# First staging step moved ahead of the gate projection, and half of a softmax moved to Pool, in a gated-delta transformer block

### What is the reference?

```python
x = layernorm(x + attn(x))         # short conv, 3 delta-rule updates a token, gated output
x = layernorm(x + xattn(x, ctx))   # 16 heads of 16, 77 keys, temperature from a small net
x = layernorm(x + ffn(x))          # 256 -> 1024 -> 256
# attn: q, k, v = silu(conv4(x @ W)); k, q normalised; beta = 2 sigmoid(x @ Wb)
#   for each token:  S *= exp(g);  for i in range(3): S += beta_i * k_i (v_i - k_i S);  o = q S
#   out = (rmsnorm(o) * rms_weight * silu(x @ Wg)) @ Wo
# xattn: scores = q k / 4; features = (mean, mean of max, mean variance of softmax(scores))
#   t = exp(clip(mlp(features)));  out = softmax(q k / (2 t)) @ v @ Wo
# ffn: h = x W1 + b1;  a = relu(h + coef * sin(theta + 0.1 h));  out = a W2 + b2
```

### What was edited?

Step -3 of batch b+1 is run by `between(b)`, on all four engines, ahead of the gate projection; the loop body starts with step -2. On PE the second feed-forward product is put inside that step, between the two halves of the key products (`mid`); on DVE the last layer norm, and on Pool its root, are put inside it too. ScalarE stages the keys of chunk 0 in the middle of the feed-forward. To allow it, convolution taps and the next x move from `x_both` to `state_all`, the tiles of the tail are laid out anew, and PSUM banks are given out anew. The beta sums go to bank 3 and are copied by ScalarE. Apart from that, the second token tile's subtraction, multiplication by the temperature and division go from DVE to Pool.

```diff
-        at = [x_both, 0]
-        tap = lay([(POOL_TILES, T)] * (CONV - 1), at)
-        x_new, = lay([(TT, D)], at)
+        tap = lay([(POOL_TILES, T)] * (CONV - 1), [state_all, 0])
+        x_new, = lay([(TT, D)], [state_all, 3 * H * P])
...
-        rnd = desk[:, 5120:5120 + FT * T].rearrange("p (f t) -> p f t", t=T)
+        rnd, = lay([(2, T)], [state_all, 3 * H * P + TT * D])
...
+        FIRST_STEP, LATER_STEPS = (-SLOTS,), range(1 - SLOTS, CH)
+        GATE_BANKS = (4, 3, 6, 7)
+        SEG_BANKS = (5, 4, 6, 7)
# Pool
                     if stage:
+                        if c == -SLOTS and mid:
+                            mid()
                         first_power(q)
...
+            def tail_scores(b):
+                pool.wait_ge(s["stat_v"], 2 * b + 2)
+                pool.tensor_tensor(qk[:, half(1), :], qk[:, half(1), :], stat[:, 0, half(1)].unsqueeze(2).to_broadcast([P, XH, SK]),
+                                   ALU.subtract).then_inc(s["d_p"], 1)
+            def tail_weights(b):
+                pool.wait_ge(s["it_v"], b + 1)
+                pool.tensor_tensor(qk[:, half(1), :], qk[:, half(1), :], inv_t[:].unsqueeze(2).to_broadcast([P, XH, SK]), ALU.mult).then_inc(s["d2_p"], 1)
+                pool.wait_ge(s["rinv_v"], 2 * b + 2)
+                pool.tensor_tensor(ex[:, half(1), :], ex[:, half(1), :], r_1[:, half(1)].unsqueeze(2).to_broadcast([P, XH, SK]), ALU.mult).then_inc(s["exn_p"], 1)
...
+                    chunks(b + 1, FIRST_STEP, lambda: norm_root(b, 2))
# ScalarE
             def decays(b):
-                act.wait_ge(s["gsum_ps"], b + 1)
+                act.wait_ge(s["norm_ps"], (CH + 1) * b + 1)
...
+                A(beta_s[:], bank[3][0:L, 4 * CH * H:5 * CH * H], ACT.Copy).then_inc(s["beta_s_a"], 1)
...
                 evacuate(0)
                 evacuate(1)
+                if more:
+                    stage_kq(b + 1, 0)
                 sine(0)
...
                 decays(b + 1)
-                stage_kq(b + 1, 0)
+                act.wait_ge(s["x2b_p"], 2 * b + 2)
+                chunks(b + 1, FIRST_STEP)
                 part(b + 1, EARLY)
# TensorE
                     if stage:
+                        if c == -SLOTS and mid:
+                            mid()
                         dots(q, 1)
...
-                pe.wait_ge(s["beta_s_v"], b + 1)
-                pe.wait_ge(s["eseg_a"], 4 * b + 4)
-                pe.wait_ge(s["gsum_a"], 2 * b + 2)
-                pe.wait_ge(s["wt_p"], b + 1)
-                for c in range(-3, CH):
+                for c in steps:
+                    if c == -SLOTS:
+                        pe.wait_ge(s["eseg_a"], 4 * b + 1)
+                        if mid:
+                            pe.wait_ge(s["hid_a"], 4 * b)
+                    if c == -1:
+                        pe.wait_ge(s["raw_a"], PARTS * BANKS * b + PARTS * BANKS)
+                        pe.wait_ge(s["wt_p"], b + 1)
                     step(c)
...
                 decays(b + 1)
-                tail_ffn_out(b, more)
+                chunks(b + 1, FIRST_STEP, lambda: tail_ffn_out(b, more))
                 part(b + 1, EARLY)
-                finish(b + 1)
# VectorE
                     if stage:
+                        if c == -SLOTS and mid:
+                            mid()
                         turned(q)
...
-                for t in range(TT):
-                    v.tensor_tensor(qk[:, half(t), :], qk[:, half(t), :], inv_t[:].unsqueeze(2).to_broadcast([P, XH, SK]), ALU.mult).then_inc(s["d2_v"], 1)
+                v.tensor_tensor(qk[:, half(0), :], qk[:, half(0), :], inv_t[:].unsqueeze(2).to_broadcast([P, XH, SK]), ALU.mult).then_inc(s["d2_v"], 1)
...
                 if more:
-                    decays(b + 1)
                     finish(b + 1)
+                    chunks(b + 1, FIRST_STEP, lambda: tail_last(b))
+                else:
+                    tail_last(b)
```

More of the change, by code:

```diff
@@ L166, in build @@
         at = [space, 0]
-        x1, x1b, x2, x2b, yln = lay([(TT, D)] * 5, at)
-        x1T, x2T = lay([(KC, T)] * 2, at)
-        qTx, kTx = lay([(XG, T), (XG, SK + 1)], at)
+        x1, x1b, x2 = lay([(TT, D)] * 3, at)
+        x1T, qTx = lay([(KC, T), (XG, T)], at)
         aoT = qTx
+        x2T, = lay([(KC, T)], at)
+        at = [space, 3 * H * P + H * L]
+        kTx, = lay([(XG, SK + 1)], at)
         vx, = lay([(D + DK,)], at, SK)
         ctxT, = lay([(KC, SK)], at)
+        x2b, yln = lay([(TT, D)] * 2, [space, 4 * H * P + H * L])
         x3 = sb("x3", [P, TT, D])
@@ L322, in part, with chunks @@
                 pool.tensor_tensor(o, o, tap[1], ALU.add).then_inc(s["add_p"], 1)
-            def chunks(b):
+            def chunks(b, steps, mid=None):
                 def squares(q):
@@ L335, in decays @@
                         pool.wait_ge(s["x_v"], 2 * (CH * b + q))
+                    else:
+                        pool.wait_ge(s["eseg_a"], 4 * b + 4)
+                        one = ones[0:BLK, 0:BLK].unsqueeze(1).to_broadcast([BLK, H, BLK])
+                        pool.tensor_tensor(wt[0:BLK, 0], one, one, ALU.subtract).then_inc(s["wt_p"], 1)
                     es = e_seg[:, H * q:H * q + H, :]
@@ L442, in between @@
                     start(b + 1)
-                    for n in range(EARLY - 1):
+                    part(b + 1, 0)
+                    part(b + 1, 1)
+                tail_scores(b)
+                if more:
+                    part(b + 1, 2)
+                tail_weights(b)
+                if more:
+                    for n in range(3, EARLY - 1):
                         part(b + 1, n)
@@ L447, in between @@
                     part(b + 1, EARLY - 1)
-                norm_root(b, 2)
+                    chunks(b + 1, FIRST_STEP, lambda: norm_root(b, 2))
+                else:
+                    norm_root(b, 2)
             start(0)
@@ L452, in _ @@
                 part(0, n)
+            chunks(0, FIRST_STEP)
             with pool.Fori(0, BATCHES - 1) as b:
-                chunks(b)
+                chunks(b, LATER_STEPS)
                 between(b, True)
-            chunks(BATCHES - 1)
+            chunks(BATCHES - 1, LATER_STEPS)
             between(BATCHES - 1, False)
@@ L485, in part @@
                     if not first(b):
-                        act.wait_ge(s["act_v"], 4 * b)
+                        act.wait_ge(s["x3_ps"], 2 * b)
                     for q in range(BANKS):
                         act.wait_ge(s["proj_ps"], PARTS * BANKS * b + BANKS * n + q + 1)
-                        A(gate[:, 2 * q:2 * q + 2, :], bank[4 + q][:].rearrange("p (j t) -> p j t", t=T), ACT.Silu).then_inc(s["raw_a"], 1)
+                        A(gate[:, 2 * q:2 * q + 2, :], bank[GATE_BANKS[q]][:].rearrange("p (j t) -> p j t", t=T), ACT.Silu).then_inc(s["raw_a"], 1)
                 else:
@@ L514, in decays @@
             def decays(b):
-                act.wait_ge(s["gsum_ps"], b + 1)
+                act.wait_ge(s["norm_ps"], (CH + 1) * b + 1)
                 A(e_in[:].rearrange("p a c -> p (a c)"), bank[3][:, 0:2 * CH * H], ACT.Exp).then_inc(s["gsum_a"], 1)
                 A(e_out[:], bank[3][0:L, 2 * CH * H:3 * CH * H], ACT.Exp).then_inc(s["gsum_a"], 1)
+                A(beta_s[:], bank[3][0:L, 4 * CH * H:5 * CH * H], ACT.Copy).then_inc(s["beta_s_a"], 1)
                 for q in range(4):
                     act.wait_ge(s["eseg_ps"], 4 * b + q + 1)
-                    A(e_seg[:, 16 * q:16 * q + 16, :].rearrange("s c t -> s (c t)"), bank[4 + q][0:L, :], ACT.Exp).then_inc(s["eseg_a"], 1)
+                    A(e_seg[:, 16 * q:16 * q + 16, :].rearrange("s c t -> s (c t)"), bank[SEG_BANKS[q]][0:L, :], ACT.Exp).then_inc(s["eseg_a"], 1)
             def stage_kq(b, q, parts=range(NHH + 1)):
@@ L531, in stage_kq, with chunks @@
                       ACT.Silu).then_inc(s["silu_a"], 1)
-            def chunks(b):
+            def chunks(b, steps):
                 def stage_v(k):
@@ L662, in step @@
                         first_turned(q)
[L664 to L667, removed]
+                for c in steps:
+                    if c == 1 - SLOTS:
+                        act.wait_ge(s["conv_v"], (PARTS - 1) * b + PARTS)
+                        act.wait_ge(s["add_p"], ADDS * (PARTS - 1) * (b + 1))
+                        stage_v(0)
                     step(c)
@@ L685, in tail_scores @@
                 for t in range(TT):
-                    act.wait_ge(s["d_v"], 2 * b + t + 1)
+                    act.wait_ge(s[("d_v", "d_p")[t]], b + 1)
                     A(ex[:, half(t), :], qk[:, half(t), :], ACT.Exp, scale=DK ** -0.5).then_inc(s["e1_a"], 1)
@@ L701, in tail_weights @@
                 for t in range(TT):
-                    act.wait_ge(s["d2_v"], 2 * b + t + 1)
+                    act.wait_ge(s[("d2_v", "d2_p")[t]], b + 1)
                     A(ex[:, half(t), :], qk[:, half(t), :], ACT.Exp).then_inc(s["e2_a"], 1)
@@ L713, in tail_x2, with tail_ffn @@
```

(77 more changed lines are left out.)

21 lines of the change are left out of this document (9 added, 12 removed).

### What does the profiler show before the change?

One profiled execution on the slowest core, in us unless ns is written; L12 is line 12 of the kernel. 1 busy time (PEld: TensorE's weight loads), 2 busy tenths in 40 slices (PEclk: granted clock), 3 DMA queues, 4 the chain that ended last, 5 costly groups with the idle time before them and its releaser, 6 DMA issues.

```text
span 4912.2 us, 168825 instructions
## 1 busy us (share of the span) xinstructions
PE 4223.9 (86%) x67680; PEld 3636.1 (74%) x67680; DVE 3362.9 (68%) x9446; ACT 2804.1 (57%) x7524; POOL 2066.6 (42%) x2135
## 2 busy tenths in 40 slices
PE   6988979889798887988879888898888988889896
PEld 5877768677687776877768777687776867778685
DVE  5776767757677576776757767567675676756774
ACT  4655646556465564665646555465555655556563
POOL 3634435353353533525334353343533436244360
PEclk8998979889798897988979888798887988889888
DMA  3010110201102011020110201102011020110100
GB/s 114 12 64 25 39 57 12 72 16 39 57 12 72 16 41 56 14 70 17 47 49 15 73 13 47 49 14 80 6 47 49 14 83 3 47 50 23 65 4 20
DMA packets 42316, 197.17 MB, mean 40 GB/s; under 512 B 5744, under 2 KB 20352, under 8 KB 20864
## 3 DMA queue, kind: packets, MB, share of 16 engines
q1 hardware_dynamic: 37120, 181.31, 11.0%
q10 hardware_dynamic: 4352, 4.20, 0.3%
HBM read 181.29 MB, written 4.19 MB: 38 GB/s over the span
## 4 chain that ended last, share of the span: by engine, by line
PE 63%; issue 17%; DVE 8%; ACT 6%; POOL 5%; DMA 0%; SPq 0%; POOLq 0%; DVEq 0%; ACTq 0%
PE bank L838 11%; PE bank L922 6%; PE bank L1015 5%; PE bank L1023 5%; PE bank L1062 4%; PE bank L956 4%; PE bank L1044 3%; PE bank L1054 2%; PE bank L874 2%; PE bank L1035 2%; PE bank L904 2%; PE bank L995 2%; ACT x_both L509 2%; DVE co L1362 1%; PE bank L998 1%
## 5 line engine op out<-in xcount | busy, mean ns | idle before, releaser
L838 PE MATMUL bank<-xT,w_part 128*128 128x256 f32 x4096 | 1021.2, 411 | 58.0 <-DVE co L1362 55.5
L838 PEld LDWEIGHTS bank<-xT,w_part 128*128 128x128 f32 x4096 | 842.4, 208 | 208.5 <-DVE co L1362 70.2
L1362 DVE SCALAR_TENSOR_TENSOR co<-bank,conv_w,co 128x253 f32<-128x253 f32 (+2 forms) x2016 | 796.5, 470 | 47.3 <-ACT co L497 47.2
L497 ACT ACTIVATE co<-bank,conv_w 128x256 f32<-128x256 f32 x896 | 366.1, 483 | 476.9 <-PE bank L838 476.5
L318 POOL TENSOR_TENSOR x_both<-x_both 128x512 f32<-128x512 f32 x112 | 142.1, 1269 | 842.9 <-ACT x_both L509 842.9
L956 PE MATMUL bank<-desk 32*32 32x64 f16 (+1 forms) x15360 | 278.5, 192 | 159.5 <-POOL desk L347 57.2
L565 ACT ACTIVATE desk<-bank 96x256 f16<-96x256 f32 x512 | 193.5, 378 | 383.1 <-PE bank L956 380.9
L922 PE MATMUL bank<-space 128*96 128x128 f32 x1536 | 276.6, 338 | 119.6 <-issue 78.1
L956 PEld LDWEIGHTS bank<-desk 32*32 32x32 f16 x15360 | 201.5, 96 | 238.4 <-issue 208.8
L1450 DVE STREAM_TRANSPOSE desk<-desk 96x256 f16<-96x256 f16 x512 | 223.2, 436 | 182.7 <-ACT desk L565 175.7
L922 PEld LDWEIGHTS bank<-space 128*96 128x96 f32 x1536 | 233.7, 208 | 134.7 <-issue 89.6
(11 more groups left out here) (247 smaller groups left out, 10469.3 us busy)
## 6 DMA issues: line engine op xcount, KB each, us to landing
w_part<-in_w_parts SPq DMA_DIRECT2D x160, 1024.0 KB, 4.9
x_both<-in_x SPq DMA_DIRECT2D x16, 256.0 KB, 2.8
x_tok<-in_x SPq DMA_DIRECT2D x16, 256.0 KB, 2.8
out_x<-x ACTq DMA_DIRECT2D x16, 256.0 KB, 2.5
ctx_sb<-in_ctx SPq DMA_DIRECT2D x16, 77.0 KB
w_o<-in_w_o SPq DMA_DIRECT2D x1, 1024.0 KB, 4.9
xwq<-in_xwq SPq DMA_DIRECT2D x1, 512.0 KB, 6.0
xwk<-in_xwk SPq DMA_DIRECT2D x1, 512.0 KB, 6.5
```

What stands on the lines that cost most here:

```text
L497: ins = A(co[:, i, :], src[:, j, :], ACT.Copy, scale=conv_w[:, i, CONV - 1:CONV])
L838: ins = MM(bank[4 + q][:, T * j:T * j + T], w_part[e][:, k, o:o + DH], xT[:, k, :], start=(k == 0), stop=(k == KC - 1))
L1362: v.scalar_tensor_tensor(o, src[:, j, 0:T - late_by], conv_w[:, tile, k:k + 1], o, ALU.mult, ALU.add).then_inc(s["tap_v"], 1)
```

### How long did it take before?

| | |
|---|---|
| time, median of 3 | 4916.47 us (4914.99 to 4925.26) |
| profiled execution, its time and span | 4914.0 us, 4912.2 us |
| PE busy | 4223.9 us (86%) |
| DVE busy | 3362.9 us (68%) |
| ACT busy | 2804.1 us (57%) |
| POOL busy | 2066.6 us (42%) |
| mean granted PE clock | 0.871 of full speed |
| chain that ended last | PE 63%, issue 17%, DVE 8%, ACT 6%, POOL 5% |

### Did it help?

The edit hardly moved the run time (-0.47%).

The changed kernel takes 4892.52 us (median of 5, 4886.33 to 4897.52) beside 4916.47 us before (4898.54 to 4925.26): ratio 0.9953, 95% interval 0.993 to 0.9976. It is faster by 0.5%; I had forecast slower by 0.5%.

A forecast was written before the change was run, and what follows sets the result against it. TensorE, ScalarE and then the loop's jump were taken to set the end in turn. Losses of 2 us and 0.5 us a pass, times 15, made 37 us, shaded to 26: 4942 us, range 4870 to 4980.

The forecast's parts named there:

- softmax half: In the softmax, one 128x1232 pass takes 2.3 us on Pool against 1.44 on DVE: 0.5 us lost in a pass.
- PE would idle about 6 us: Ahead of the moved staging step, PE waits for the first exponential of e_seg, expected near 2208.3: about 6 us idle.
- The second feed-forward product ends 9 us later: On PE, this product, started at 2201.95 before, first needs an exponential of e_seg and ends 9 us later.
- the gate's Silus near 2230: On ScalarE, gate activations behind layer norm, transpose and a table load end near 2230, where it was 2218.3.
- After its jump of about 4 us: At ScalarE's loop start, 2.2 us of staging follows the jump; first power near 2236.4, not 2234.6: 2 us lost.
- Sum: Over the whole loop, 2.5 us lost in each of 15 passes, 37 us slower, shaded to 26 us for idle gaps.
- The way to the other side: Other slack hides the e_seg wait and the gate's late end; 4 us won in each pass, 4860 us; faster 0.30.
- the 11.4: On PE in the loop, 11.4 us from the first staging step's first product to the next step's powers, each pass.

### Why was the prediction wrong?

The main cause of the measured 0.5%: the first staging step left the serial start of the loop body. The time from the end of the gate's last Silu to ScalarE's first copy of the powers (the small products that invert a chunk, step -2 of the next batch) was 16.81 us in the kernel before, and is 3.85 us in the changed one (mean of 14 passes of each trace). Of these 12.96 us, 12.72 were paid ahead of it: the gate's last Silu ends 33.96 us behind the decay sums and not 21.24. So the copy comes 0.24 us earlier, and the stage behind it, up to VectorE's first use of a state product, takes 29.54 us, not 30.65. There the second powers start 0.98 us behind the copy instead of 1.62, since a sum of Pool's that they waited for is now ready long before, and the stage spends 26.3 us at half clock, not 28.4. With the softmax half undone the ratio to the kernel before is 0.9928, and with the softmax half alone 0.9999, so the moved step carries the gain.

The end of one pass on ScalarE, up to the first copy of the powers (last line), first in the kernel before, then in the changed one (start us, us, engine, line, operation). L490 and L517 are the gate's Silus, ACTq is the issue of the store.

```profile
2217.72 0.60 ACT L490 ACTIVATE desk<-bank 128x512 f32<-128x512 f32 x1 [1.13 <-PE bank L838]
2217.93 0.38 ACTq L745 DMA_DIRECT2D out_x<-x  x1
...
2222.43 1.27 ACT L537 ACTIVATE space<-co 128x256 f32<-128x256 f32 x3 [4.11 <-issue]
...
2234.55 0.36 ACT L565 ACTIVATE desk<-bank 96x256 f16<-96x256 f32 x1
```

```profile
2218.61 0.60 ACT L517 ACTIVATE desk<-bank 128x512 f32<-128x512 f32 x1
2218.81 0.38 ACTq L776 DMA_DIRECT2D out_x<-x  x1
2219.10 1.57 ACT L517 ACTIVATE desk<-bank 128x512 f32<-128x512 f32 x3
2222.43 1.27 ACT L565 ACTIVATE space<-co 128x256 f32<-128x256 f32 x3 [1.76 <-issue]
...
2224.27 0.36 ACT L593 ACTIVATE desk<-bank 96x256 f16<-96x256 f32 x1
```

- *PE would idle about 6 us for an exponential of the decays.* Right: 6.23 us in one pass, 5.0 us in the mean of 15. (The terms given for its start add up to 2207.35 and not 2208.3.) Taking the 2.9 us of key staging away from ahead of those exponentials brought the wait to 2.6 us in the mean and the time from ratio 0.9953 to 0.9876. With 5.0 of the 12.7 us by which the gate's last Silu is later, this wait is the largest piece of what was given back.
- *The second feed-forward product ends 9 us later, the gate's Silus near 2230 and not 2218.3.* Right but for 1 us each: counted from the decay sums the product ends 10.2 us later, and the last Silu 12.7 us later, where 11.7 was forecast.
- *After its jump of about 4 us ScalarE still stages values and keys for 2.2 us, and the first copy comes 2 us later than before.* This is the step that failed. I took the 4.11 us in which ScalarE stood idle in the trace before as a fixed price behind the last Silu. It is not. The last instruction ahead of ScalarE's jump (the branch from the end of the loop body to its start) is the issue of its store. In the kernel before that issue stands 0.39 us ahead of the last Silu's end, as each Silu waits for its gate product. In the changed kernel the Silus are late and the products long done, so the store is issued 1.86 us ahead of that end, and the jump runs under the Silus. From the store's issue to ScalarE's first activation of the next pass it is 4.09 us before and 3.86 us after (means), nearly the same; behind the last Silu's end it is 3.70 and 2.02 us. With 1.83 us of work the copy comes 3.85 us behind that end, where I had 6.2 (and the terms I gave add up to 2236.2, not 2236.4). The copy comes 0.2 us earlier than before, not 1.9 us later. A wait for the last Silu ahead of ScalarE's jump raised the gap from 2.02 to 2.78 us (0.76 of the 1.86 us of head start) and the ratio to 1.0011; the same wait ahead of PE's jump gave 0.9991. And in the kernel before, moving PE's wait behind the jump gave 1.0% by itself, without moving any work. The page "Advanced Engine Details and Errata" of the Trainium skill, section Engine Queue Depths, gives ScalarE 8 queued instructions; that fits the rows above, where the store, which stands behind the gate's four Silus in ScalarE's list, was issued at 2218.81 while three of them ran until 2220.67.
- *What follows the copy stays the same.* Not said, but assumed: it fell by 1.1 us up to the first use of a state product.
- *The softmax half loses 0.5 us in a pass.* Its mechanism was right: Pool's 2.25 us against my 2.3, and a variance that comes 0.8 to 1.0 us later. But the earlier transposes gave back 1.5 us, and in time the half alone was worth nothing (0.9999, interval 0.9986 to 1.0012).
- *Sum.* I forecast 2.5 us lost in a pass, 37 us in all, shaded to 26; the profiled passes are 1.5 us shorter. Of these 4 us, 2.1 lie in the first copy, 1.1 in the stage behind it, and 1.0 in the softmax stages, and smaller ones go both ways. The feed-forward stage, with no edit in PE's work, was 0.85 us longer, with 4.9 us at half clock and not 3.2.
- *The way to the other side* named 4 us won of the 11.4; 1.5 were. It put the cause on slack that hides the wait and the gate's late end. Neither was hidden; it was the jump.

Left open: why a jump takes as long as it does, 2.78 us of ScalarE's from the end of a wait and 4 to 5 us of PE's; and how much of the 0.5% is the clock's, as 77.0 us of a pass were at half clock and not 79.2.

### What carries over to other kernels?

An idle gap at the top of a loop body is no fixed price: look at which wait is the last one ahead of the jump. A wait that can stand behind the jump belongs there; here moving one line gave 1.0%, twice what the whole rearrangement gave. Count an engine's jump from the last instruction that its list holds ahead of it, not from the end of the engine's work: instructions still queued can cover it. When work is moved out of a serial stretch, list what its inputs wait for in the new place: here 2.9 us of activations in the wrong slot took 0.8%. Splitting a chain of short vector passes with a slower engine gained nothing here (ratio 0.9999), as ScalarE and then VectorE waited for the slower half.

### What did the runs show of the hardware?

The loop's jump took PE 4.9 us (kernel before) and 4.1 us (with the wait put into the changed kernel) from the end of the wait ahead of it (means of 14 passes). With no wait for the Silus there, 0.8 us showed behind PE's last gate product in the changed kernel (0 to 1.9), and 2.5 us in the kernel before with the wait moved (1.2 to 4.2). On ScalarE 3.6 to 4.1 us passed from the issue of the store to the first activation of the next pass, in the mean of each of the seven traces without a wait behind the store, whether the store was issued 0.39 or 1.86 us ahead of the last Silu's end.

Two vector passes at once slow each other when both have two inputs in SBUF. A pass of 128x1232 on Pool took 2.25 us beside a DVE reduction (one input) and 3.51 us beside a DVE pass with two inputs, and that kind of DVE pass took 2.57 us, not 1.44, beside a Pool pass of 1.27 us. In the trace of the kernel before the same two met, and there DVE took 1.44 us and Pool 2.55:

```profile
2118.27 1.44 DVE L1593 TENSOR_TENSOR desk<-desk,stat 128x1232 f32<-128x1232 f32 x1
2118.28 2.55 POOL L322 TENSOR_TENSOR co<-co,x_both 128x512 f32<-128x512 f32 x1
```

The times nearly add up: 1.27 + 1.44 is 2.71, and 2.57 and 2.55 were measured; 2.25 + 1.44 is 3.69, and 3.51 was measured. The page "GPSIMD Engine Reference" of the Trainium skill, section Specifications, says that Pool's SBUF interfaces are shared with VectorE, with contention with DVE instructions that have two SBUF inputs. The traces agree.

PE idled 6.23 us ahead of the moved step, and the clock fell to its lower level, 1.2 GHz, and stayed there into the feed-forward product. The stages of the changed kernel in windows (us, busy us and instructions of each engine, granted clock, DMA share, GB/s):

```profile
2192.00:2198.00 6.00, 0.00 (x0) 0.00 (x0) 5.78 (x13) 3.64 (x8) 0.00 (x0) 0.52 0.00 0
2198.00:2202.00 4.00, 3.97 (x74) 3.60 (x75) 1.26 (x6) 1.34 (x3) 2.58 (x3) 0.50 0.01 4
2202.00:2206.00 4.00, 4.00 (x11) 3.17 (x11) 1.56 (x6) 0.00 (x0) 0.25 (x1) 0.52 0.00 0
2206.00:2210.00 4.00, 4.00 (x20) 3.54 (x19) 0.00 (x0) 0.00 (x0) 0.00 (x0) 1.00 0.00 0
```

That product took 9.48 us where it took 8.83 (means of 14 passes: 9.78 and 8.82). The scatter between executions of one kernel was larger than I had reckoned with: 4852.56 to 4893.03 us with the softmax half undone.
